# The norm of the odd token tiles ahead of the first expert layer: applied by GpSimd instead of ScalarE

## The chip, the cores and the metric

The kernel runs on one core of a Trainium2 chip. The metric is the device time of one execution in microseconds (us), as the median of several runs. Matrix products run on TensorE (PE in the profile), elementwise work on VectorE (DVE), ScalarE (ACT) and GpSimd (POOL), and DMA is issued by SyncE (SP) and, where it is indirect, by GpSimd. The engines run side by side, each through its own list of instructions in order, and wait for each other by semaphores.

## What is computed

The whole program is a small tower of two blocks on 16 sequences of 129 tokens with 512 channels. A tokenizer makes the tokens; then come a gated scan, a first mixture of experts (8 experts, two of them for each token, and a shared expert), a gated linear attention, and a second mixture of experts, each as `h = h + layer(layernorm(h))`. The change lies at the layernorm ahead of the first mixture of experts:

```python
def _layernorm(x, axis=-1, eps=1e-05):
    m = jnp.mean(x, axis=axis, keepdims=True)
    v = jnp.var(x, axis=axis, keepdims=True)
    return (x - m) / jnp.sqrt(v + eps)
...
h = h + _L0_ffn_ref(_layernorm(h, axis=-1), ...)
```

## The kernel before, in words

Tokens stand in 17 tiles (`T`): 16 of 128 rows, and tile 16 with the 16 first tokens of the sequences. `hb` holds `h`, `xn` the normalized tokens. Both are kept in SBUF as 128 partitions by 17 tiles by 512 values in float32.

A layernorm has three steps. While the layer before ends, VectorE takes the statistics of each tile (`take_stats`, line 516). `norm.solve` (line 524) makes mean and variance of all tiles and then the inverse deviation by a few instructions of 17 values each (lines 550 to 560). Last comes the apply, one instruction for each tile, which the even and odd tiles do in different ways:

- even tiles: VectorE, `norm.apply` (line 562, instruction on line 565), a tensor_scalar that subtracts the mean and multiplies by the inverse deviation, both read as a column with one value for each partition. It raises the semaphore `xr`.
- odd tiles: ScalarE, an activation `Identity` with scale `rstd` and bias `nmr` (line 1554). It raises `xr_odd`. For this VectorE makes `nmr = -mean * rstd` in one more instruction (line 1230), and ScalarE waits for it through the norm's semaphore (line 1565).

Behind the apply every tile goes through the same steps, in a pipeline over four PSUM banks. TensorE transposes it by four matmuls with the identity (`turn_tile`, line 576; called in line 1681), as soon as its apply is done and its bank is free again. ScalarE copies the transposed tile into `xnT`, rounded (`turned_out`, line 584). VectorE makes the rest by a difference of PSUM and that copy into `xnL` (`lo`, line 1239). A bank is free again when both are done. After each second group of four tiles TensorE makes the router's scores of 512 tokens (`scores`, line 1668), and the last two groups of scores wait for the copy and the difference of all 17 tiles. Routing, and the first block of the shared expert, follow.

The order on each engine is written out by hand. VectorE does the applies of tiles 0 and 2, then for each tile j the apply of tile j + 3 (where that is even) and the difference of tile j; behind tile 3 comes a small difference for the router's weights (line 1257). ScalarE does the applies of tiles 1 and 3, then for each tile j the copy of j and the apply of tile j + 4 (where that is odd); behind tile 3 comes the rounding of the router's weights (line 1575), behind tile 16 the rounding of the first shared weights (line 1561). GpSimd's list for this layer begins in line 1493 with the wait for the routing (`ROUTED`); its work there is indirect DMA. SP stores the normalized rows to HBM (lines 1089 and 1090) once it has seen all applies through `xr` and `xr_odd`, and then loads the next shared weights (`shared(1)`) when the first ones have been split.

GpSimd does elementwise work in other places, which show its prices: products of two tensors in the tokenizer (lines 408 and 411), sums in the scan (lines 753 and 758), and products in the attention (line 2072).

The variable `made` is `None` for the first expert layer alone; the second one's norm is applied in another way, which the change leaves as it is.

Of the kernel before, what the change touches and what calls it, by code (L numbers as in the profile page):

```python
# [11 lines left out]
ALU = mybir.AluOpType  # L12
ACT = mybir.ActivationFunctionType
# [9 lines left out]
T = NB + 1  # L23
# [48 lines left out]
def is_first(i):  # L72
    return isinstance(i, int) and i == 0
# [395 lines left out]
def tile_rows(t):  # L469

    return NB if isinstance(t, int) and t == T - 1 else P
# [438 lines left out]
def ffn_layer(nc, sem, sb, ps, d, dram, g, name, F, NSH, before, xr, made, split_w, beside=None):  # L910
# [8 lines left out]
    hb, ident, norm = g.h, g.ident, g.norm  # L919
    xn = Arena(g.low).take(T, D)  # L920
# [41 lines left out]
    sg, m1, m2, wt = a.take(T), a.take(T), a.take(T), a.take(2, T)  # L962
# [29 lines left out]
    if split_w:  # L992
# [1 line left out]
        raw_in, part_st = g.weights_loaded, g.parts_stored  # L994
        R0, S0 = TOK_LOADED, TOK_STORED
        phr, plr, txl, thl = sem("expert_part_hi"), sem("expert_part_lo"), sem("rowsT_lo_ready"), sem("e_hiddenT_lo_ready")
    nmr, solved, xr_odd, X0 = m1, [], g.xn_by_scalar, T // 2
    g_in, G0 = g.rows_gathered, 16 * (NTILE // DEEP) if split_w else 0
    xg_of = [xg[:, 0], xg[:, 1], hb[:, 0, :], hb[:, 1, :]]
    ey_of = [ey[:, 0], ey[:, 1], hb[:, 2, :], hb[:, 3, :]]  # L1000
# [34 lines left out]
    def chunk_of(c):  # L1035

        return (P, KW) if c < KD else (P, full * D) if c == KD else (FR[-1], D)
# [188 lines left out]
    def vector(v):  # L1226
        if made is None:
            norm.solve(v)
            c = norm.chain(v)
            c.put(v.scalar_tensor_tensor(out=nmr, in0=norm.mv[:, :, 0], scalar=-1.0, in1=norm.rstd, op0=ALU.mult, op1=ALU.mult))  # L1230
            norm.closed(c)
            solved.append(norm.count)

        def lo(t, u):
# [39 lines left out]
        c = norm.chain(v)  # L1274
# [216 lines left out]
            body(t, t % DEEP)  # L1491

    def gpsimd(p):
        p.wait_ge(rt, ROUTED)
        p.wait_ge(zs, 16)
        p.wait_ge(sgm, 1)

        def scatter(n):
            t, j = divmod(n, 2)
            r = tile_rows(t)  # L1500
            p.indirect_dma_start(out=slots, out_offset=bass.IndirectOffsetOnAxis(ap=pos_u[0:r, j, t:t + 1], axis=0),  # L1501
                                 in_=tab_u[0:r, t, j, :], in_offset=None).then_inc(scat if n < SCATS else yst[n - SCATS], 16)

        def beside_adds(n):

            p.wait_ge(acc, T - AHEAD + n)
            scatter(n)

        if split_w:
            for n in range(T):  # L1510
                beside_adds(n)
            rest = list(range(T, 2 * T))
            for n in range(NE * CHUNKS):
                x = n % SLOTS
                rows, w = chunk_of(n % CHUNKS)
                p.wait_ge(phr, n + 1)
                p.tensor_tensor(part[0:rows, x, 1, 0:w], raw[0:rows, x, 0:w], part[0:rows, x, 0, 0:w], ALU.subtract).then_inc(plr, 1)  # L1517
                for k in rest[:3]:
                    scatter(k)
                rest = rest[3:]  # L1520
        else:
            for n in range(2 * T):
                beside_adds(n)
        p.wait_ge(xs, 4 * 16)
        p.wait_ge(ix, 16)
        p.wait_ge(rp, T + 1)

        for t in range(NTILE + LAG):
            if t < NTILE:
                if t >= DEEP:  # L1530
                    p.wait_ge(tx, t - DEEP + 1)
                elif t == 2:
                    p.wait_ge(xs, 5 * 16)
                p.indirect_dma_start(out=xg_of[t % DEEP], out_offset=None, in_=xd,  # L1534
                                     in_offset=bass.IndirectOffsetOnAxis(ap=idx_u[:, t, 0:1], axis=0)).then_inc(g_in[t % DEEP], 16)
            if t >= LAG:
                o = t - LAG
                if o == 0:
                    p.wait_ge(hst, 16 * NQ)
                before_it = [p.value_load(landed[0:1, x, o:o + 1], min_val=Y0, max_val=Y0 + 16 * (NTILE // DEEP)) for x in range(DEEP)]  # L1540
                p.wait_ge(eyr, o + 1)
                for x in range(DEEP):
                    p.wait_ge(yst[x], before_it[x])
                p.indirect_dma_start(out=hd, out_offset=bass.IndirectOffsetOnAxis(ap=idx_u[:, o, 0:1], axis=0),
                                     in_=ey_of[o % DEEP], in_offset=None, compute_op=ALU.add).then_inc(yst[o % DEEP], 16)

    def scalar(s):
        def turn(t, u):
            s.wait_ge(turned, t + 1)
            turned_out(s, ps[:, u, :], xnT, t).then_inc(tev, 1)  # L1550

        def ready(t):
            if made is None and t % 2 and t < T:
                s.activation(xn[:, t, :], hb[:, t, :], ACT.Identity, bias=nmr[:, t:t + 1], scale=norm.rstd[:, t:t + 1]).then_inc(xr_odd, 1)

        def split(b, u):

            s.wait_ge(w_in, 32 * (b + 1))
            if not (isinstance(b, int) and b < 2):
                s.wait_ge(dn, b * T - T)  # L1560
            s.activation(whl[:, u, 0], wraw, ACT.Copy).then_inc(whr, 1)


        if made is None:
            s.wait_ge(norm.sem, solved[0])
        ready(1)
        ready(3)

        def quarter(q):
            for j in range(4):  # L1570
                turn(4 * q + j, j)
                ready(4 * q + j + 4)
            if is_first(q):
                s.wait_ge(r_in, 7 * 16)
                s.activation(wrh, wr, ACT.Copy).then_inc(wrr, 1)

        for q in range(NQ):
            quarter(q)
# [73 lines left out]
    def tensor(t):  # L1652
# [181 lines left out]
        expert_down(NTILE - 1, 1, weights_of(NTILE - 1))  # L1834

    return sync, vector, gpsimd, scalar, tensor, stored, ed


# [540 lines left out]
def tower(nc, d, out):  # L2379
    with ExitStack() as ctx:  # L2380
# [18 lines left out]
        tok = tokenizer(nc, sem, sb, ps, d, h0, g.h, h_in, [*g.weights_loaded, g.parts_stored[0]], g.parts_stored[1:])  # L2399
        scan = scan_layer(nc, sem, sb, ps, d, h_in, g, g.scratch_at)  # L2400
        ffn0 = ffn_layer(nc, sem, sb, ps, d, dram, g, "ffn0", 256, 4, scan[5], xn_ready[0], None, False, lambda sp: gla[6](sp))
        gla = gla_layer(nc, sem, sb, ps, d, dram["h"], h_in, H_LOADED, g, lambda sp: sp.wait_ge(ffn0[6], NTILE), (ffn0[6], NTILE), ffn0[5], xn_ready[1], gla_rest)
        ffn1 = ffn_layer(nc, sem, sb, ps, d, {**dram, "h": out}, g, "ffn1", 352, 11, lambda sp: sp.wait_ge(gla[5], 5), xn_ready[1], gla_rest, True)
        block = ctx.enter_context(nc.Block())

# [120 lines left out]
```

## Time and profile before

| What | Value |
|---|---|
| Median of three runs | 1501.57 us (1500.65 to 1503.5) |
| Time of the profiled execution | 1504.54 us |
| Span of that execution (what the trace covers) | 1502.8 us |
| Mean granted TensorE clock in it | 0.965 of full speed |
| Busy: TensorE, weight loads | 1338.1 us (89%), 1040.0 us (69%) |
| Busy: VectorE, ScalarE, GpSimd | 815.6 us (54%), 387.2 us (26%), 473.5 us (32%) |

Times in the rows below are microseconds from the start of the span; durations are in microseconds where nothing else is said. L565 is line 565 of the kernel. The program's names of tiles in SBUF are those of larger areas: `held` has `h` and the norm's columns, `moe_xn` the normalized tokens, `moe_rounded` the transposed ones. PE is busy in this profile while a matmul is in its pipeline, so that matmuls overlap; a run of them is read by its starts.

### The profile page before, as it was taken

To read this page: it belongs to the slowest core of one execution; us is meant where nothing else is said; L and a number is where in the kernel's file an instruction comes from. 1 tells how busy PE (TensorE), PEld (TensorE's weight loads), DVE (VectorE), ACT (ScalarE), POOL (GpSimd) and SP (SyncE) were. 2 spreads that over 40 slices of the span, in tenths; PEclk is the share of its full clock that TensorE was granted. 3 is DMA by queue.
4 is the path that set the end of the run, shared out by engine and by line. 5 is a ranking of instruction groups with operands and counts; after the bars stand their busy time and mean duration, and the time that the engine had idled before them with its cause. 6 is when DMAs were issued, how large, how long until landed. Compare 5 with 4: busy or idle time off the path is not lost.

```text
span 1502.8 us, 22388 instructions
## 1 busy us (share of the span) xinstructions
PE 1338.1 (89%) x6727; PEld 1040.0 (69%) x6728; DVE 815.6 (54%) x1685; ACT 387.2 (26%) x764; POOL 473.5 (32%) x343
## 2 busy tenths in 40 slices
PE   0458759999999999499998899999999989999997
PEld 0445348887444444257775788888888879999996
DVE  8976987554222222845668755555555543333332
ACT  3125052211111111333234222333323212222221
POOL 0635320541444443001211057332333223333332
PEclk9988979999999999689999999999999999999999
DMA  4670026005955554400003215656666589777433
GB/s 96 141 182 0 1 95 223 23 16 192 347 89 91 91 90 58 139 23 0 1 1 109 103 51 185 228 199 212 208 207 206 215 311 356 192 199 192 76 70 43
DMA packets 80468, 197.66 MB, mean 132 GB/s; under 512 B 12128, under 2 KB 23264, under 8 KB 76896
## 3 DMA queue, kind: packets, MB, share of 16 engines
q1 hardware_dynamic: 60304, 154.79, 30.3%
q0 software_dynamic: 20096, 42.02, 15.3%
q8 instruction: 35, 0.57, 0.2%
q14 instruction: 33, 0.27, 0.1%
HBM read 112.24 MB, written 81.02 MB: 129 GB/s over the span
## 4 chain that ended last, share of the span: by engine, by line
PE 77%; DVE 13%; issue 4%; ACT 2%; DMA 2%; POOLq 1%; POOL 0%; SPq 0%; DVEq 0%; ACTq 0%
PE ps L1657 25%; PE ps L1724 19%; PE ps L1786 9%; PE ps L2223 6%; PE ps L1812 5%; PE ps L1754 2%; PE ps L576 2%; PE ps L1800 1%; PE ps L2192 1%; DVE held L516 1%; PE ps L817 1%; PE ps L882 1%; PE ps L883 1%; PE ps L1668 1%; DVE held L1412 1%
## 5 line engine op out<-in xcount | busy, mean ns | idle before, releaser
L1724 PE MATMUL ps<-moe_rounded 128*128 128x384 f32 (+2 forms) x1800 | 374.8, 350 | 0.0
L1724 PEld LDWEIGHTS ps<-moe_rounded 128*128 128x128 f32 x1800 | 326.3, 188 | 33.3
L1412 DVE SCALAR_TENSOR_TENSOR held<-ps,moe_scratch,held 128x512 f32<-128x512 f32 (+1 forms) x255 | 187.6, 747 | 181.0 <-PE ps L1657 180.9
L1657 PE MATMUL ps<-moe_expert_parts,moe_rows_parts 128*128 (+1 forms) x1320 | 256.3, 347 | 2.6 <-DVE moe_rows_parts L1436 1.5
L1657 PEld LDWEIGHTS ps<-moe_expert_parts,moe_rows_parts 128*128 128x128 f32 (+1 forms) x1320 | 217.5, 188 | 15.6 <-issue 3.3
L1657 PE MATMUL ps<-moe_rounded 128*128 128x512 f32 (+1 forms) x765 | 216.8, 399 | 11.2 <-DVE moe_rounded L1394 10.9
L1422 DVE TENSOR_TENSOR moe_scratch<-moe_scratch,ps 128x256 f32<-128x256 f32 (+1 forms) x80 | 37.7, 472 | 235.5 <-ACT moe_scratch L1639 235.5
L1657 PEld LDWEIGHTS ps<-moe_rounded 128*128 128x128 f32 (+1 forms) x765 | 137.6, 184 | 36.8 <-DVE moe_rounded L1394 12.3
L1786 PE MATMUL ps<-moe_experts,moe_scratch 128*128 x320 | 144.1, 593 | 0.6 <-issue 0.6
L1517 POOL TENSOR_TENSOR moe_split_parts<-moe_scratch,moe_split_parts 128x704 fp32r<-128x704 f32 (+2 forms) x48 | 88.7, 1854 | 173.3 <-ACT moe_split_parts L1621 173.3
L1501 POOL DMA_INDIRECT slot_tokens<-moe_scratch x68 | 73.7, 1083 | 165.3 <-DVE held L1412 158.6
L1639 ACT ACTIVATE moe_scratch<-ps 128x256 f32<-128x256 f32 (+1 forms) x80 | 34.0, 425 | 332.0 <-PE ps L1786 193.0
L1608 ACT ACTIVATE moe_scratch<-ps 128x384 f32<-128x384 f32 (+2 forms) x75 | 38.7, 516 | 306.8 <-PE ps L1724 306.8
L1786 PEld LDWEIGHTS ps<-moe_experts,moe_scratch 128*128 128x128 f32 x320 | 57.7, 190 | 58.8 <-issue 58.8
L2223 PE MATMUL ps<-gla_rounded 128*128 128x512 f32 x384 | 96.0, 407 | 1.9 <-ACT moe_scratch L2139 1.9
L463 PE MATMUL ps<-sb 128*64 128x128 f32 x512 | 33.5, 290 | 63.4 <-DVE sb L395 56.2
L2223 PEld LDWEIGHTS ps<-gla_rounded 128*128 128x128 f32 x384 | 73.6, 195 | 18.4 <-issue 3.0
L576 PE MATMUL ps<-held,moe_xn 128*128 128x128 f32 (+1 forms) x268 | 40.0, 295 | 48.3 <-DVE moe_xn L565 41.5
L1812 PE MATMUL ps<-moe_experts,moe_scratch 128*128 x160 | 75.4, 593 | 1.1 <-DVE moe_scratch L1444 1.1
L576 PEld LDWEIGHTS ps<-held,moe_xn 128*128 128x128 f32 (+1 forms) x268 | 33.7, 154 | 61.6 <-issue 33.3
L463 PEld LDWEIGHTS ps<-sb 128*64 128x64 f32 x512 | 30.5, 146 | 65.8 <-POOL sb L411 56.6
L1534 POOL DMA_INDIRECT held<-xn_rows,moe_scratch x40 | 39.3, 983 | 94.7 <-PE ps L1754 53.8
(327 smaller groups left out, 1666.8 us busy)
## 6 DMA issues: line engine op xcount, KB each, us to landing
moe_expert_parts<-expert_parts SPq DMA_DIRECT2D x8, 3840.0 KB, 13.3
expert_parts<-moe_split_parts SPq DMA_DIRECT2D x32, 704.0 KB, 3.7
moe_scratch<-in_ffn_gate_up SPq DMA_DIRECT2D x32, 352.0 KB, 5.0
xn_rows<-moe_xn SPq DMA_DIRECT2D x2, 4096.0 KB, 13.3
moe_experts<-in_ffn_gate_up SPq DMA_DIRECT2D x8, 1024.0 KB, 11.0
expert_parts<-moe_split_parts SPq DMA_DIRECT2D x8, 1024.0 KB, 4.6
moe_scratch<-in_ffn_sh_gate_up SPq DMA_DIRECT2D x15, 512.0 KB, 3.4
tokens<-sb SPq DMA_DIRECT2D x32, 128.0 KB, 3.1
```

The lines of the kernel that those rows point to most:

```text
L463: mm = t.matmul(ps[half, 2 * u + b, h * TJ:(h + 1) * TJ], ub[:, u, hh, :], rhs[:, u, hh, :], start=(n == 0), stop=(n == 1))
L576: ins = t_eng.transpose(ps_bank[:, k * r:(k + 1) * r], xn[0:r, t, k * P:(k + 1) * P], ident[0:r, 0:r])
L1412: v.scalar_tensor_tensor(out=hb[0:rows, t, :], in0=ps[0:rows, ADDED[t % 3], :], scalar=sg[0:rows, t:t + 1], in1=hb[0:rows, t, :], op0=ALU. ...
L1501: p.indirect_dma_start(out=slots, out_offset=bass.IndirectOffsetOnAxis(ap=pos_u[0:r, j, t:t + 1], axis=0), in_=tab_u[0:r, t, j, :], in_off ...
L1517: p.tensor_tensor(part[0:rows, x, 1, 0:w], raw[0:rows, x, 0:w], part[0:rows, x, 0, 0:w], ALU.subtract).then_inc(plr, 1)
L1534: p.indirect_dma_start(out=xg_of[t % DEEP], out_offset=None, in_=xd, in_offset=bass.IndirectOffsetOnAxis(ap=idx_u[:, t, 0:1], axis=0)).the ...
L1608: s.activation(unit_sil(u, m), unit_banks(u, m)[0], ACT.Silu).then_inc(silr, 1)
L1657: mm = t.matmul(out, lhs(k, x), rhs(k, y), start=(k == 0 and i == 0), stop=(k == ks - 1 and i == 2))
L1724: mm = t.matmul(unit_banks(u, m)[j], weights(k, x, j), xT[y][:, k, unit_cols(m)], start=(k == 0 and i == 0), stop=(k == KD - 1 and i == 2))
L1786: mm = t.matmul(ps[:, u, 0:2 * F], xgT[:, u, k], exg(e, k, 0, 2 * F), start=(k == 0), stop=(k == KD - 1))
L1812: mm = t.matmul(ps[:, 6 + u, :], ehT[0:FR[f], u, f, :], exd(e, f, FR[f]), start=(f == 0), stop=(f == NF - 1))
L2223: mm = t.matmul(out[0:r], xT[:, j % 2, x, k, 0:r], w[:, y, k, :], start=(k == 0 and i == 0), stop=(stop and k == KD - 1 and i == 2))
```

## The change

For the first expert layer, the instruction that makes `nmr` goes, ScalarE's eight applies of the odd tiles and its wait for the norm go, and GpSimd gets eight `norm.apply` (the instruction that VectorE uses for the even tiles), in the order of the tiles, ahead of its waits for the routing. It waits for the norm once. The semaphore that says that an odd tile is done stays the same, and so do those who wait for it.

```diff
-    nmr, solved, xr_odd, X0 = m1, [], g.xn_by_scalar, T // 2
+    solved, xr_odd, X0 = [], g.xn_by_scalar, T // 2
...
     def vector(v):
         if made is None:
             norm.solve(v)
-            c = norm.chain(v)
-            c.put(v.scalar_tensor_tensor(out=nmr, in0=norm.mv[:, :, 0], scalar=-1.0, in1=norm.rstd, op0=ALU.mult, op1=ALU.mult))
-            norm.closed(c)
             solved.append(norm.count)
...
     def gpsimd(p):
+        if made is None:
+            p.wait_ge(norm.sem, solved[0])
+            for t in range(1, T, 2):
+                norm.apply(p, xn, hb, t).then_inc(xr_odd, 1)
         p.wait_ge(rt, ROUTED)
...
-        def ready(t):
-            if made is None and t % 2 and t < T:
-                s.activation(xn[:, t, :], hb[:, t, :], ACT.Identity, bias=nmr[:, t:t + 1], scale=norm.rstd[:, t:t + 1]).then_inc(xr_odd, 1)
-
...
-        if made is None:
-            s.wait_ge(norm.sem, solved[0])
-        ready(1)
-        ready(3)
-
         def quarter(q):
             for j in range(4):
                 turn(4 * q + j, j)
-                ready(4 * q + j + 4)
```

## Rows read from the trace of the kernel before

**Rows 1.** The page, the chain that ended last: shares of the span by engine.

```profile
PE 77%; DVE 13%; issue 4%; ACT 2%; DMA 2%; POOLq 1%; POOL 0%; SPq 0%; DVEq 0%; ACTq 0%
```

**Rows 2.** The same chain from 200 to 222 us: start, length, engine, output, line.

```profile
202.53 0.18 DVE moe_scratch L1230
...
203.22 1.98 PE ps L576 x8
...
205.83 0.70 ACT moe_xn L1554
...
208.25 0.66 PE ps L576 x4
...
208.94 0.63 PE ps L576 x4
...
215.01 1.75 PE ps L576 x16
...
219.63 2.20 PE ps L1668 x16
```

**Rows 3.** Windows: busy PE, PEld, DVE, ACT, POOL; PE's clock, DMA share, GB/s.

```profile
203.00:206.20 3.20, 2.98 (x14) 2.98 (x15) 1.82 (x5) 2.83 (x5) 0.00 (x0) 0.50 0.00 0
206.20:209.00 2.80, 2.04 (x17) 1.56 (x16) 2.50 (x6) 2.80 (x7) 0.00 (x0) 1.00 0.00 0
209.00:219.60 10.60, 9.96 (x64) 6.51 (x65) 9.85 (x18) 8.81 (x17) 0.00 (x0) 1.00 0.13 48
```

**Rows 4.** VectorE's waits from 204.9 to 219.6 us: total, times, longest.

```profile
DVE moe_rounded L1239 <- ACT moe_rounded L584: 2.3, 5, 1.4
```

**Rows 5.** Timeline of GpSimd, 180 to 262 us: its first work behind the stretch.

```profile
256.37 1.15 POOL L1501 DMA_INDIRECT slot_tokens<-moe_scratch  x1 [58.97 <-DVE held L1412]
```

**Rows 6.** Groups of ScalarE, 202.4 to 219.6 us: busy, mean ns, idle before.

```profile
L1554 ACT ACTIVATE moe_xn<-held,moe_scratch 128x512 f32<-128x512 f32 x8 | 6.5, 822 | 12.3 <-DVE moe_scratch L1230 12.3
```

**Rows 7.** Line 576 up to 206.04 us: ns min/median/max, first and last start.

```profile
L576 PE MATMUL ps<-held,moe_xn x13: 421/421/475, 203.2 to 205.8; 128*128 128x128 f32 x13
```

**Rows 8.** Timeline of ScalarE, 205.9 to 208.2 us: the copies of tiles 2 and 3.

```profile
206.43 1.07 ACT L584 ACTIVATE moe_rounded<-ps 128x512 fp32r<-128x512 f32 x2
```

**Rows 9.** Timeline of VectorE, 202.5 to 206.2 us: the applies of tiles 0 and 2.

```profile
202.63 1.00 DVE L565 TENSOR_SCALAR moe_xn<-held 128x512 f32<-128x512 f32 x2
```

**Rows 10.** Line 565, 748.4 to 749 us: ns min/median/max of two applies.

```profile
L565 DVE TENSOR_SCALAR moe_xn<-held x2: 537/1030/1524, 748.0 to 748.5; 128x512 f32<-128x512 f32 x2
```

**Rows 11.** Groups of VectorE, 202.4 to 219.6 us.

```profile
L1239 DVE TENSOR_TENSOR moe_rounded<-ps,moe_rounded 128x512 fp32r<-128x512 f32 (+1 forms) x17 | 10.9, 658 | 2.3 <-ACT moe_rounded L584 2.3
```

**Rows 12.** Groups of GpSimd by form, 40 to 200 us.

```profile
L758 POOL TENSOR_TENSOR held<-sb,held 128x512 f32<-128x512 f32 x9 | 11.1, 1270 | 25.8 <-ACT sb L810 25.8
L411 POOL TENSOR_TENSOR sb<-sb 128x512 f32<-128x512 f32 x8 | 8.5, 1066 | 0.0
```

**Rows 13.** Line 2072 on GpSimd, whole span: ns min/median/max.

```profile
L2072 POOL TENSOR_TENSOR moe_xn<-moe_scratch x17: 1270/1287/2869, 676.7 to 802.1; 128x512 f32<-128x512 f32 x16, 16x512 f32<-16x512 f32 x1
```

**Rows 14.** Timeline at 748.2 us: GpSimd's operation beside the applies of rows 10.

```profile
748.20 1.53 POOL L2072 TENSOR_TENSOR moe_xn<-moe_scratch 128x512 f32<-128x512 f32 x1 [6.45 <-DVE moe_scratch L1999]
```

**Rows 15.** Timeline at 699.2 us: GpSimd, and VectorE right behind it.

```profile
699.22 1.29 POOL L2072 TENSOR_TENSOR moe_xn<-moe_scratch 128x512 f32<-128x512 f32 x1 [6.83 <-DVE moe_scratch L1999]
699.26 1.28 DVE L551 TENSOR_SCALAR held<-held 128x4 int32<-128x4 int32 x1
```

**Rows 16.** Timeline at 716.6 us: GpSimd behind four applies of VectorE.

```profile
716.63 2.87 POOL L2072 TENSOR_TENSOR moe_xn<-moe_scratch 128x512 f32<-128x512 f32 x1 [7.55 <-DVE moe_scratch L1999]
```

**Rows 17.** Timeline at 802 us: two differences of VectorE beside GpSimd.

```profile
801.95 1.28 DVE L1239 TENSOR_TENSOR moe_rounded<-ps,moe_rounded 128x512 fp32r<-128x512 f32 x2
802.11 1.27 POOL L2072 TENSOR_TENSOR moe_xn<-moe_scratch 128x512 f32<-128x512 f32 x1 [4.63 <-DVE moe_scratch L1999]
```

**Rows 18.** Windows: 260 to 300 us, in the shared expert; columns as in rows 3.

```profile
260.00:300.00 40.00, 40.00 (x197) 34.95 (x196) 21.14 (x31) 7.31 (x12) 20.71 (x20) 1.00 0.07 21
```

## The prediction

> **What bounds the kernel now.** The page's chain of work that ended last comes first: TensorE carries 77% of it, VectorE 13%, ScalarE 2%, GpSimd almost nothing [rows 1]. The change acts in one short stretch, so the next view is the same chain between 200 and 222 us [rows 2]. It shows the norm's solution ending in line 1230, the first apply on VectorE (line 565), and from 203.22 us a mostly unbroken run of TensorE: transposes (line 576) and router scores (line 1668). Only at one place do the other engines carry it: from 205.83 to 208.25 us the chain goes through ScalarE's apply of tile 5 (0.70 us), ScalarE's copy of tile 2, and then VectorE's difference of tile 2 and apply of tile 6. From 208.25 to 219 us it is TensorE again. The stretch ends at 219.63 us, when the last scores start; they need the last copy and the last difference of all 17 tiles.
>
> The windows then show how much room the other engines have [rows 3]. From 209 to 219.6 us TensorE is busy 9.96 of 10.60 us, VectorE 9.85 and ScalarE 8.81. So this stretch has three engines near their limit, and the one on the chain leads by little. VectorE's waits between 204.9 and 219.6 us come to 2.3 us, of which the longest, 1.4, lies ahead of tile 0 [rows 4]: behind tile 0 it has 0.9 us in hand over 14.6 us. GpSimd has nothing at all there, and its next work comes at 256.37 us after 58.97 us of idling [rows 5].
>
> **What is removed.** ScalarE loses eight applies of 0.82 us [rows 6]. That is 6.6 us of work, but only tile 5's is on the path. Thirteen matmuls start evenly from 203.22 to 205.84 us and take 0.42 us each [rows 7], so the twelfth, tile 2's last, ended at 206.04 us, while ScalarE came to its copy at 206.43 [rows 8]; without the apply it comes at once, which is worth 0.39 us there. Behind 208.25 us ScalarE's time is given back to nobody, since TensorE and VectorE set the pace. VectorE loses the 17-element instruction of line 1230; the first apply started 0.1 us behind it, at 202.63 [rows 9], so 0.1 us at the start is saved, of which TensorE passes on part. Together I take -0.45 us. The wait for the norm only changes its engine.
>
> **What is added: eight applies on GpSimd.** The trace of before has no such operation on that engine. From below it is bounded by VectorE's price for the same work, 0.54 us (the shorter of two in [rows 10]); less I exclude, since a two-tensor operation of 128x512 takes VectorE 0.66 us [rows 11] and GpSimd 1.07 us or more. From above it is bounded by two passes, one for the subtraction and one for the product, at the price of a 128x512 two-tensor operation, 1.07 us [rows 12]: 2.1 us. Two-tensor operations of that size take 1.07 us (line 411) or 1.27 us (line 758) here, and the new one reads one tensor instead of two; I take 1.1 us, near the lower of these rows. Both ends are kept for the range.
>
> In the Trainium skill, GPSIMD Engine Reference, section 3.1, a best case of 769 ns is given for a loop over 512 elements with one input. No run here shows it; by that figure (an estimate for this instruction) the sum below would come to about 0 instead of +1.0 us.
>
> At 1.1 us the odd tiles are no bottleneck. GpSimd starts at about 202.6 us and needs, with what it waits itself, some 1.2 us a tile: tile 1 is there at 204.0, tile 3 at 205.2, tile 5 at 206.4, tile 7 at 207.7, tile 15 at about 212.2. TensorE took tile 1 at 204.1, tile 3 at 205.84 (the thirteenth matmul), tile 7 at 208.94 and tile 15, the last of four in the run from 215.01 us, at about 216.1 us [rows 2].
>
> **What GpSimd meets.** GpSimd and VectorE do not run side by side on such operations. At 748.20 us GpSimd started a 128x512 operation of line 2072, usually 1.29 us [rows 13, 14]; VectorE's apply behind it took 1.52 us instead of 0.54 [rows 10], so it waited 0.98 us. At 699.22 us GpSimd started the same, and VectorE's 4-element line 551, issued 0.04 us later, took 1.28 us, as long as GpSimd [rows 15]. The other way round, GpSimd's operation at 716.63 us took 2.87 us, 1.58 us more than usual, behind four applies of VectorE [rows 16]. But two differences of line 1239 beside a GpSimd operation at 802.11 us took 1.28 us for both, their usual pace [rows 17]. So of VectorE's work in the stretch, the nine applies and the small line 1257 (two SBUF inputs; it stands for the likelier, waiting, case) are exposed, and the 17 differences are not.
>
> The Trainium skill (SBUF — State Buffer, section "Who interferes with whom") states it as an exclusive lock: a tensor_scalar in a two-port mode, or an operation with two SBUF inputs, and a GpSimd instruction block each other fully, and whoever comes first keeps the ports for its whole instruction. The trace agrees (1.52 against 0.54 us); without this rule the sum would end at -0.45 us, with it at +1.0 us, so the rule speaks against this change.
>
> **The sum.** GpSimd works from 202.6 to about 212.2 us without a pause. Into this fall, behind tile 0's difference, VectorE's applies of tiles 4, 6, 8 and 10 and line 1257: five operations, the last one doubtful; call it 4.3. Each finds GpSimd somewhere in its instruction, so it waits between 0 and 0.85 us (0.98 scaled by 1.1 over 1.29), 0.45 us in the mean: 1.9 us. Tile 2's apply also waits, but is not needed before 204.9 us. VectorE's room takes some of it: of its 0.9 us, about 0.4 us lies where it can be used, the rest ahead of ScalarE's copies at the end. So -0.45 + 1.9 - 0.4 = +1.0 us at 219.63 us. From there the delay is passed on: the scores, the routing and the first shared block follow one another, and TensorE is busy for 40.00 of the 40 us from 260 us on [rows 18]. The bounds of this case are -0.4 us (the operations happen to fit) and +2.6 us (they meet badly).
>
> Queues: on GpSimd the eight applies stand ahead of its waits for the routing, and end over 40 us before that wait does [rows 5]. SP waits for the odd applies before it stores the normalized rows; the last even apply, tile 16's, comes later than GpSimd's last, so this store moves with VectorE, by about 1 us, and no transfer on the chain starts earlier or later by itself.
>
> The profiled execution took 1504.54 us (span 1502.8 and 1.7 around it), 3.0 us above the median of the three runs. Against its own time the sum is 1505.5 us, against the median **1502.6 us**. A measurement of this kernel can tell about 0.2%, or 3 us, from no change: the three runs alone spread over 2.9 us.
>
> **Rivals.**
> - *GpSimd is quick or seldom in the way.* If one apply takes 0.54 to 0.8 us, GpSimd is through by about 210 us and meets tiles 4, 6 and line 1257 alone, at 0.3 us each; 0.9 - 0.45 - 0.4 is about 0, and -0.45 us if they miss each other. For it: one input instead of two. Against it: no GpSimd row of this size is under 1.07 us [rows 12]. Time 1501.1 to 1501.6, say 1501.3 us.
> - *GpSimd becomes the pace of the odd tiles* (slower). Tile 15 must be ready at about 216.1 us, 13.5 us behind GpSimd's start, so it decides from 1.69 us a tile, waits included, or about 1.5 us for the instruction; each further 0.1 us costs 0.8 us. At 2.1 us and 0.2 us of waits, less 0.05 us of overlap, eight tiles end at 220.6 us: +4.5 us, 1506.1 us. For it: two operations with a column operand each, on an engine not seen doing them. Against it: two inputs cost 1.07 to 1.27 us.
> - *Every meeting costs a whole instruction.* If GpSimd's next instruction always gets in first, five of VectorE's wait 0.98 us each: 4.9 - 0.45 - 0.4 = +4.0 us, 1505.6 us. For it: the row of 1.52 us. Against it: at 716.63 us VectorE got in four times [rows 16].
>
> **How the numbers follow.** The forecast has 0.60, the quick GpSimd 0.19, the slow one 0.11, the full waits 0.07; 0.03 is left for a gain that I can't name. The first two stay within 3 us, so no change has 0.79; the two slow ones make 0.18 slower, the rest 0.03 faster. TensorE's clock adds a little to the range: it stood at 0.50 of full speed until 206.2 us and at 1.00 behind it [rows 3], after 2.98 of 3.20 us of work, and a late tile 1 could shift that step. The range goes from 1500.2 (the quick case less 0.9 us, by which the lowest run lies under the median) to 1505.6 us (full waits and most of the slow GpSimd).
>
> **What would show it.** Right: GpSimd's eight applies at 1.0 to 1.3 us, back to back from 202.6 to about 212 us; three to five of VectorE's applies at 0.7 to 1.5 us instead of 0.54 in that time; ScalarE's copy of tile 2 within 0.1 us of TensorE; the last scores at about 220.6 instead of 219.63 us, as measured from the norm's last instruction. Wrong: applies of VectorE all at 0.54 us, a tile waited for from GpSimd (TensorE idle before an odd tile), or the stretch no longer while the end moves.

## The result, and the profile after

| | Before | After |
|---|---|---|
| Median of 19 runs each | 1502.25 us (1500.65 to 1505.66) | 1506.48 us (1503.77 to 1509.92) |
| Time of the profiled execution | 1504.54 us (span 1502.8) | 1506.53 us (span 1504.7) |
| Norm's last instruction (line 560) ends, to start of the last scores | 17.13 us | 20.87 us |

The ratio of the times is 1.0026, with an interval of 1.0019 to 1.0034: 2.9 to 5.1 us slower, 3.9 us in the middle. The stretch that the change edits grew by 3.74 us in the profiled executions, which lies in that interval, so the loss is born there. Its two ends are the end of line 560 and the first matmul of the scores that need all 17 tiles; they are used for every kernel below, because the time at which the norm ends moves by some us from execution to execution (199.1 to 202.5 us). Of before, the first end is in its timeline:

```profile
202.32 0.18 DVE L560 SCALAR_TENSOR_TENSOR held<-held 128x17 f32<-128x17 f32 x1
```

and the second at 219.63 us [rows 2]. After, the page's chain of work that ended last has a share for GpSimd where it had none [rows 1], and from 199 to 222 us the same chain (start, length, what) reads as follows. (From line 1230 on the lines are lower than before: 1239 is 1236 now, 1257 is 1254, 1668 is 1659.)

```profile
PE 77%; DVE 13%; issue 4%; ACT 2%; DMA 2%; POOL 1%; POOLq 1%; SPq 0%; DVEq 0%; ACTq 0%
```

```profile
199.73 0.19 DVE held L560
199.92 0.09 issue
200.01 13.09 POOL moe_xn L565 x6
213.10 0.04 issue
213.15 0.66 PE ps L576 x4
213.80 1.86 PE ps L1659 x8
...
216.14 1.09 ACT moe_rounded L584 x2
...
217.26 0.66 PE ps L576 x4
```

Where before had TensorE from 208.25 us on, six applies of GpSimd in a row carry the path for 13.09 us. Only then does TensorE come, with tile 11. GpSimd sets the end too, though the chain names ScalarE's copies ahead of tile 15's transposes (217.26 us). These copies, which end at 217.23 us, are of tiles 12 and 13, and tile 15 only needs the bank of tile 11, whose copy had ended at 214.44 us and whose difference at 216.79 us. What came last for it was its own apply: the source view of line 565 (min, median, max in ns, first and last start) and the timeline show eight of GpSimd's back to back until 217.21 us, and the weight load of tile 15 waiting for them:

```profile
L565 DVE TENSOR_SCALAR moe_xn<-held x9: 524/540/939, 199.9 to 217.4; 128x512 f32<-128x512 f32 x8, 16x512 f32<-16x512 f32 x1
L565 POOL TENSOR_SCALAR moe_xn<-held x8: 2065/2074/2354, 200.0 to 215.1; 128x512 f32<-128x512 f32 x8
```

```profile
200.01 17.20 POOL L565 TENSOR_SCALAR moe_xn<-held 128x512 f32<-128x512 f32 x8 [5.20 <-DVE held L560]
...
217.26 0.42 PEld L576 LDWEIGHTS ps<-held,moe_xn 128*128 128x128 f32 x4 [0.52 <-POOL moe_xn L565]
```

GpSimd's apply takes 2.07 us, four times VectorE's 0.54 us. The last of eight ends 17.30 us behind the norm. From there to the last scores it is 3.57 us: the transposes of tiles 15 and 16, one group of scores between them, and tile 16's copy and difference. Before, tile 15's transposes, the last four of the sixteen from 215.01 us [rows 2], led the last scores by about as much, 3.5 us. So the sum 17.30 + 3.57 = 20.87 us is the measured stretch.

The waits from 199 to 221 us (total, times, longest) confirm it: TensorE and its weight loads now wait for GpSimd, and ScalarE, freed of its applies, waits for TensorE (13.8 of its 23.0 us lie ahead of tile 0's copy, 9.2 behind it).

```profile
ACT moe_rounded L584 <- PE ps L576: 23.0, 11, 13.8
...
PEld ps L576 <- POOL moe_xn L565: 4.3, 6, 1.2
...
PE ps L576 <- POOL moe_xn L565: 2.1, 4, 0.8
```

The windows show the same, and TensorE's clock:

```profile
199.91:203.60 3.69, 2.29 (x10) 1.90 (x11) 2.52 (x4) 0.62 (x2) 3.59 (x2) 0.50 0.00 0
203.60:207.80 4.20, 3.84 (x17) 3.04 (x16) 3.37 (x6) 2.48 (x5) 4.20 (x3) 0.50 0.00 0
207.80:220.78 12.98, 11.02 (x69) 6.87 (x68) 10.42 (x18) 6.66 (x13) 9.41 (x5) 1.00 0.15 55
```

From 207.80 us on, TensorE is busy for 11.02 of 12.98 us, where it had 9.96 of 10.60 [rows 3]. The step from 0.50 to 1.00 of full speed (1.2 to 2.4 GHz) came 7.9 us behind the norm instead of 3.7. Here TensorE waits for GpSimd at the odd tiles anyway, and the sum above leaves no room for a cost of the late step; in some kernels below it costs time.

What GpSimd meets can be read pair by pair in the timeline, in short windows so that the instructions stand apart:

```profile
202.36 2.06 POOL L565 TENSOR_SCALAR moe_xn<-held 128x512 f32<-128x512 f32 x1
202.93 0.54 DVE L565 TENSOR_SCALAR moe_xn<-held 128x512 f32<-128x512 f32 x1
...
204.42 2.25 POOL L565 TENSOR_SCALAR moe_xn<-held 128x512 f32<-128x512 f32 x1
205.66 0.54 DVE L565 TENSOR_SCALAR moe_xn<-held 128x512 f32<-128x512 f32 x1
...
213.07 2.07 POOL L565 TENSOR_SCALAR moe_xn<-held 128x512 f32<-128x512 f32 x1
213.25 0.87 DVE L565 TENSOR_SCALAR moe_xn<-held 128x512 f32<-128x512 f32 x1
...
215.13 2.07 POOL L565 TENSOR_SCALAR moe_xn<-held 128x512 f32<-128x512 f32 x1
215.24 0.94 DVE L565 TENSOR_SCALAR moe_xn<-held 128x512 f32<-128x512 f32 x1
```

VectorE's apply waits where it comes 0.18 or 0.11 us into GpSimd's: less its own 0.54 us, it got going at 213.58 and 215.64 us, 0.51 us into GpSimd's instruction both times. The one that came 0.57 us into it took 0.54 us, so it did not wait at all. The one that came at 1.24 us did not wait either; there GpSimd's took 2.25 instead of 2.07 us. The same at 207.98 us, 1.33 us into GpSimd's: no wait, and GpSimd's took 2.32 us. Runs 1 and 6 below repeat the first part (apart from the first instruction of each, which itself began behind an apply of VectorE): nine applies that came 0.10 to 0.38 us into such an instruction got going 0.49 to 0.50 us into it, and three that came 0.64 to 0.66 us into it did not wait. So the port is free for VectorE from about 0.5 us into the instruction, and at 1.33 us it still is. It is not free to the end: by the two instructions that grew, GpSimd wanted the port again about 1.6 us into its own (an estimate: the apply's end, less the growth). No apply came later than 1.33 us, so what VectorE would wait there is not shown. VectorE's excess over 0.54 us is 1.1 us in all nine applies, from those of tiles 2, 12 and 14.

In the Trainium skill, the SBUF — State Buffer page, section "Who interferes with whom", has whoever comes first keep the ports for its whole instruction. Line 2072 came near to that [rows 14]: the apply got going 1.27 us into GpSimd's 1.53 us. The pair at 202.36 and 202.93 us does not agree, and for this instruction the measurement decides.

### The profile page after: what moved, and what is told of

Same layout as the page of the kernel before. It is cut to its first block, busy times and chain, and to the rows that moved or that the text cites. A ratio compares the mean times of both kernels' runs of the same rounds, so it can differ in the third digit from the quotient of the medians.

```text
span 1504.7 us, 22387 instructions
## 1 busy us (share of the span) xinstructions
PE 1338.6 (89%) x6727; PEld 1041.1 (69%) x6728; DVE 817.2 (54%) x1684; ACT 382.0 (25%) x756; POOL 490.6 (33%) x351
## 4 chain that ended last, share of the span: by engine, by line
PE 77%; DVE 13%; issue 4%; ACT 2%; DMA 2%; POOL 1%; POOLq 1%; SPq 0%; DVEq 0%; ACTq 0%
PE ps L1648 25%; PE ps L1715 20%; PE ps L1777 9%; PE ps L2214 6%; PE ps L1803 5%; PE ps L1745 2%; PE ps L576 2%; PE ps L1791 1%; PE ps L2183 1%; DVE held L516 1%; PE ps L882 1%; PE ps L883 1%; PE ps L817 1%; DVE held L1409 1%; PE ps L2271 1%
```

## The experiments

Three theories were put against each other. **P**, the price: an apply costs GpSimd 2.07 us, so GpSimd paces the odd tiles and TensorE waits for it. **L**, the meetings: the loss comes from VectorE and GpSimd keeping each other from the port. **C**, the clock: the loss comes from TensorE's later step to full clock. Each kernel's stretch (from line 560's end to the last scores) is told beside its time, since times of single executions scatter by more than most differences here. Diffs are against the kernel after, except where it says before; an edit that brings line 1230 (`nmr`) back is marked so.

**1. ScalarE keeps tiles 1 and 3.** Line 1230 is back; GpSimd has the six later tiles, with a semaphore of its own.

```diff
+    by_pool = [5, 7, 9, 11, 13, 15]
...
-            for t in range(1, T, 2):
-                norm.apply(p, xn, hb, t).then_inc(xr_odd, 1)
+            for t in by_pool:
+                norm.apply(p, xn, hb, t).then_inc(xr_pool, 1)
...
+            if made is None and t in by_scalar:
+                s.activation(xn[:, t, :], hb[:, t, :], ACT.Identity, bias=nmr[:, t:t + 1], scale=norm.rstd[:, t:t + 1]).then_inc(xr_odd, 1)
```

> ScalarE applies tiles 1 and 3, GpSimd tiles 5 to 15; nothing is left out. The stretch is counted from the end of line 560 to the start of the last scores: 17.13 us before, 20.86 us after the change. Theory P (GpSimd's apply of 2.07 us paces the odd tiles): here GpSimd has tile 5 ready 2.2 us behind the norm, tile 7 at 4.2, tile 15 at 12.5 us, each before TensorE wants it (4.4, 6.4, 13.6 us), so nothing waits for GpSimd; the stretch is 16.5 to 17.2 us, the whole kernel within 1 us of the kernel before, most likely 0.4 us faster. Theory L (VectorE's waits for GpSimd's port are what costs): six of eight GpSimd instructions are still there, so about six eighths of the loss stay: stretch 19 to 20 us, 2 to 3 us slower than before. Theory C (TensorE's late step to full clock costs): the early tiles come from ScalarE as before, the step comes at 3.7 us behind the norm as before, and all of the loss goes; C and P give the same here and differ in x2.

Stretch 17.62 us (199.06 to 216.68), 3.25 us shorter than after. Ratio to before 0.9993 (0.9984 to 1.0002). With two tiles of lead, GpSimd is done 12.75 us behind the norm and no longer waited for, though its instruction is no faster:

```profile
L565 DVE TENSOR_SCALAR moe_xn<-held x9: 525/726/936, 199.2 to 213.7; 128x512 f32<-128x512 f32 x8, 16x512 f32<-16x512 f32 x1
L565 POOL TENSOR_SCALAR moe_xn<-held x6: 2063/2063/2357, 199.2 to 209.7; 128x512 f32<-128x512 f32 x6
```

So six such instructions fit and eight do not. The stretch is still above the expected 16.5 to 17.2 us. What is left over before's 17.13 us, 0.5 us, goes with VectorE's applies, whose median is 0.73 instead of 0.54 us and through which this run's chain goes from 201.57 to 208.74 us: the meetings exist, and they are small.

**2. GpSimd only subtracts the mean.** The multiplication by the inverse deviation is left out in the odd tiles.

```diff
-                norm.apply(p, xn, hb, t).then_inc(xr_odd, 1)
+                p.tensor_scalar(xn[:, t, :], hb[:, t, :], norm.mv[:, t, 0:1], None, ALU.subtract).then_inc(xr_odd, 1)
```

> As the kernel after the change, but GpSimd only subtracts the mean: the multiplication by the inverse deviation is left out for the odd tiles. Theory P, with an instruction that makes two passes: one operation costs 0.9 to 1.2 us instead of 2.07, GpSimd stays ahead of TensorE, and the stretch is 16.7 to 18.3 us (17.13 before, 20.86 after), the kernel 0.4 us faster to 1.2 us slower than before; this is the case that the prediction forecast. Theory L: as many meetings as after the change, so the stretch stays over 19 us. If the price is that of the operands and not of the operations, the instruction stays over 1.5 us and the stretch over 18.5 us.

```profile
201.38 13.15 POOL L1494 TENSOR_SCALAR moe_xn<-held 128x512 f32<-128x512 f32 x8 [5.19 <-DVE held L560]
```

One operation costs GpSimd 1.55 us undisturbed (1.66 us median), not half of 2.07 and not the expected 0.9 to 1.2. Eight end 13.25 us behind the norm, and TensorE waits for GpSimd only once, at tile 1. The stretch is 17.75 us (201.29 to 219.04), 3.1 us shorter than after, with the meetings as they were: VectorE's excess is 1.1 us, the same as after. Ratio 0.9989 (0.9979 to 0.9999). The same excess beside a stretch that is 3.1 us shorter speaks against L. So does the clock against C: TensorE's step to 1.00 came late here too, 6.52 us behind the norm, and the stretch is short. (This instruction keeps VectorE out in its later part as well: applies that came 1.07 and 1.10 us into it waited until 1.30 us.)

**3. No meetings: ScalarE takes the even tiles.** Line 1230 is back; VectorE has no applies at all.

```diff
-            if made is None and t % 2 == 0:
-                norm.apply(v, xn, hb, t).then_inc(xr, 1)
+            pass
...
+            if made is None and t % 2 == 0 and t < T:
+                r = tile_rows(t)
+                s.activation(xn[0:r, t, :], hb[0:r, t, :], ACT.Identity, bias=nmr[0:r, t:t + 1], scale=norm.rstd[0:r, t:t + 1]).then_inc(xr, 1)
```

> GpSimd applies the odd tiles as after the change; the even tiles go from VectorE to ScalarE, so VectorE has no apply left in the stretch and meets GpSimd at one small instruction only. Nothing is left out. Theory P: GpSimd's eight instructions take 2.07 us each, all alike, and tile 15 is ready 16.6 us behind the norm (17.3 after the change); the stretch is 19.9 to 20.6 us, 3 us longer than before. Theory L: without meetings the loss is gone, stretch 17 to 17.6 us.

GpSimd's instruction takes the same time with no apply of VectorE beside it, and the chain is GpSimd from the norm to tile 15:

```profile
L565 POOL TENSOR_SCALAR moe_xn<-held x8: 2062/2064/2083, 200.9 to 215.3; 128x512 f32<-128x512 f32 x8
```

```profile
200.64 0.19 DVE held L560
...
200.93 16.49 POOL moe_xn L565 x8
217.46 0.66 PE ps L576 x4
...
220.99 2.21 PE ps L1672 x16
```

Stretch 20.17 us (200.82 to 220.99), ratio 1.0021 (1.0012 to 1.0031). With every meeting of two applies taken away, 3.04 of the 3.74 us stay; the other 0.70 us is the 0.71 us by which GpSimd's work shrank, from 17.20 to 16.49 us. P holds; beside it L is worth 0.7 us, and only as far as the meetings lengthen GpSimd's own instructions.

**4. Seven forms of GpSimd's instruction.** As in 3, with the odd tiles done by: the apply (tiles 1, 15), one operation (3), both operations with constants (5), one with a constant (7), two halves of 256 columns (9), a copy (11), multiply then add with columns (13). Most tiles thus miss part of the norm.

```diff
+            norm.apply(p, xn, hb, 1).then_inc(xr_odd, 1)
+            p.tensor_scalar(xn[:, 3, :], hb[:, 3, :], mean(3), None, ALU.subtract).then_inc(xr_odd, 1)
+            p.tensor_scalar(xn[:, 5, :], hb[:, 5, :], 0.25, 0.5, ALU.subtract, ALU.mult).then_inc(xr_odd, 1)
...
+            p.tensor_copy(xn[:, 11, :], hb[:, 11, :]).then_inc(xr_odd, 1)
+            p.tensor_scalar(xn[:, 13, :], hb[:, 13, :], inv(13), nmr[:, 13:14], ALU.mult, ALU.add).then_inc(xr_odd, 1)
```

> GpSimd applies the odd tiles and ScalarE the even ones, so that VectorE is out of GpSimd's way; each odd tile gets another form of GpSimd's instruction, and most are not normalized rightly (mean or scale left out). Measured so far: two operations with columns 2.06 us undisturbed, one operation with a column 1.55. If the price is a base and 0.51 us for each operation: tile 3 (one, column) 1.55, tile 7 (one, constant) 1.55, tile 5 (two, constants) 2.06, the halves of tile 9 (two, columns, 256 wide) 1.1 each, tile 11 (copy) 1.04, tile 13 (multiply, then add, columns) 2.06 us. If the columns are what costs, the constants are cheaper: tile 5 about 1.0 and tile 7 about 1.0 us.

GpSimd's timeline, in the order of the tiles (line 565 is the apply):

```profile
201.80 2.08 POOL L565 TENSOR_SCALAR moe_xn<-held 128x512 f32<-128x512 f32 x1 [5.41 <-DVE moe_scratch L1230]
203.87 1.55 POOL L1497 TENSOR_SCALAR moe_xn<-held 128x512 f32<-128x512 f32 x1
205.41 1.92 POOL L1498 TENSOR_SCALAR moe_xn<-held 128x512 f32<-128x512 f32 x1
207.30 1.48 POOL L1499 TENSOR_SCALAR moe_xn<-held 128x512 f32<-128x512 f32 x1
208.79 1.21 POOL L1500 TENSOR_SCALAR moe_xn<-held 128x256 f32<-128x256 f32 x1
...
211.16 0.60 POOL L1502 COPY moe_xn<-held 128x512 f32<-128x512 f32 x1
211.76 0.76 POOL L1503 TENSOR_SCALAR moe_xn<-held,moe_scratch 128x512 f32<-128x512 f32 x1
```

Column or constant matters little (2.08 and 1.92, 1.55 and 1.48 us), and half the columns still cost 1.21 us, so some 0.34 us does not shrink with them (2 x 1.21 - 2.08, an estimate from two widths). What matters is the operations: multiply then add, two operations with two columns, takes 0.76 us, half of what one subtraction takes. The expected price, a base and 0.51 us for each operation, thus missed for the copy (1.04 us) and for multiply then add (2.06 us). The kernel ran once, at 1503.56 us.

**5. GpSimd for tile 5 alone.** As 1, with `by_pool = [5]`: the one apply of ScalarE that was on the path.

> GpSimd applies tile 5 alone, ScalarE the other odd tiles; nothing is left out. This is the one apply of ScalarE that lay on the chain of before. Theory P: GpSimd is done 2.4 us behind the norm, long before tile 5 is wanted (4.4), and meets VectorE's apply of tile 2 alone, which is not urgent; ScalarE copies tile 2 at once, 0.39 us sooner; stretch 16.6 to 17.0 us (17.13 before), a gain of about 0.03% that the total can't show. If the prediction's gain of 0.45 us is not there: 17.1 us or more.

```profile
205.25 1.12 ACT L584 ACTIVATE moe_rounded<-ps 128x512 fp32r<-128x512 f32 x2 [0.26 <-PE ps L576]
```

The shortest stretch of all, 16.79 us (201.67 to 218.46). ScalarE's copy of tile 2 starts 3.58 us behind the norm, 3.93 before [rows 8]; the gain of 0.34 us is what this copy no longer waits. VectorE met GpSimd once, at tile 2, for 0.29 us. The time is not to be told from before: 0.9998 (0.9989 to 1.0007).

**6. Before, with GpSimd beside it.** The kernel before keeps all its applies; GpSimd does its eight as well, into a buffer that nobody reads; VectorE waits for the eight only behind the last scores. It holds the meetings and not the pace.

```diff
+            p.wait_ge(norm.sem, solved[0] - 1)
+            for t in range(1, T, 2):
...
+                p.tensor_scalar(ey[:, t // 2 % 2, :], hb[:, t, :], norm.mv[:, t, 0:1], norm.rstd[:, bass.ds(t, 1)], ALU.subtract, ALU.mult).then_inc(g.h_ready, 1)
```

> The kernel before, and beside it GpSimd's eight applies into a buffer that nobody reads; all 17 tiles come from VectorE and ScalarE as before. This shows GpSimd's presence without its pace. Theory P: VectorE's applies wait 0 to 0.4 us each, 1.5 us together as in the run with tiles 1 and 3 on ScalarE, and the stretch is 17.5 to 18.4 us (17.13 before, 20.86 after the change): a sixth to a third of the loss. Theory L (the meetings cost the loss): 20 to 21 us.

```profile
199.27 16.76 POOL L1501 TENSOR_SCALAR moe_scratch<-held 128x512 f32<-128x512 f32 x8 [5.21 <-DVE held L560]
```

```profile
L565 DVE TENSOR_SCALAR moe_xn<-held x9: 537/833/941, 199.3 to 214.1; 128x512 f32<-128x512 f32 x8, 16x512 f32<-16x512 f32 x1
```

VectorE's applies lose 2.0 us in all, of which the stretch gets 0.9: 18.03 us (199.16 to 217.19) against 17.13. None waits longer than about 0.4 us (0.941 less 0.537). Ratio 1.0004 (0.9995 to 1.0014). This is L by itself, with GpSimd at work through the whole stretch: a quarter of the loss.

**7. Half the columns.** As 1, with all eight odd tiles: GpSimd applies columns 256 to 511, ScalarE 0 to 255.

```diff
+                p.tensor_scalar(xn[:, t, 256:512], hb[:, t, 256:512], norm.mv[:, t, 0:1], norm.rstd[:, bass.ds(t, 1)], ALU.subtract, ALU.mult).then_inc(xr_pool, 1)
...
+                s.activation(xn[:, t, 0:256], hb[:, t, 0:256], ACT.Identity, bias=nmr[:, t:t + 1], scale=norm.rstd[:, t:t + 1]).then_inc(xr_odd, 1)
```

> Each odd tile is shared: GpSimd applies columns 256 to 511, ScalarE columns 0 to 255; nothing is left out. GpSimd's instruction should be at about 1.1 us, which is the price that the prediction took for the whole tile. Theory P: tile 15 is ready 9 to 10 us behind the norm, GpSimd paces nothing, and the stretch is 17.0 to 18.2 us, between the kernel before (17.13) and the prediction's sum (18.1). Theory L: eight instructions, eight meetings, stretch over 19 us.

At 1.21 us each undisturbed (1.38 to 1.50 us for the three that met VectorE's applies), near the price that the forecast took, GpSimd's eight end 10.45 us behind the norm, and TensorE waits for them once, at the start, for 0.2 us. Stretch 17.33 us (201.40 to 218.73), VectorE's excess 0.42 us, ratio 0.9993 (0.9984 to 1.0003).

**8. The same function, multiplied first.** GpSimd computes x * rstd + nmr, with line 1230 back, which is what ScalarE did.

```diff
-                norm.apply(p, xn, hb, t).then_inc(xr_odd, 1)
+                p.tensor_scalar(xn[:, t, :], hb[:, t, :], norm.rstd[:, t:t + 1], nmr[:, t:t + 1], ALU.mult, ALU.add).then_inc(xr_odd, 1)
```

> As after the change, eight odd tiles on GpSimd, but as a product with the inverse deviation and a sum with -mean times that (VectorE's small instruction for that column comes back); the same function, nothing is left out. The run of forms gave 0.76 us for this pair of operations, against 2.06 for subtract and multiply. Theory P: GpSimd is done 6.4 us behind the norm and paces nothing; it meets at most three of VectorE's applies; stretch 16.6 to 17.2 us (17.13 before, 20.86 after the change). Theory L: at least half of the eight meetings stay, 19 us or more. If the stretch is short, the change's loss is the price of its pair of operations.

```profile
201.20 6.87 POOL L1497 TENSOR_SCALAR moe_xn<-held,moe_scratch 128x512 f32<-128x512 f32 x8 [5.40 <-DVE moe_scratch L1230]
...
204.00 1.02 DVE L565 TENSOR_SCALAR moe_xn<-held 128x512 f32<-128x512 f32 x1
```

```profile
204.10:207.44 3.34, 3.34 (x17) 3.16 (x17) 3.34 (x7) 2.44 (x6) 3.34 (x5) 0.50 0.00 0
207.44:218.25 10.81, 10.15 (x67) 6.71 (x66) 9.79 (x18) 6.10 (x13) 0.63 (x1) 1.00 0.13 49
```

Eight applies take 6.87 us instead of 17.20, the stretch is 17.37 us (200.88 to 218.25), 3.50 us shorter than after, and the ratio to before is 0.9994 (0.9985 to 1.0003). One changed pair of operations gives back all of the loss that can be measured. It missed its expected stretch of 16.6 to 17.2 us: TensorE is now at work without a pause (3.34 of 3.34 us) but at 0.50 of full speed until 6.56 us behind the norm, 2.8 us longer than before, and one meeting of 0.48 us (the apply of 1.02 us) remains. The one gain of the change, at ScalarE's copy, does not come through.

**9. GpSimd applies all 17 tiles**, with multiply and add; VectorE and ScalarE apply none.

```diff
+            for t in range(T):
+                r = tile_rows(t)
+                p.tensor_scalar(xn[0:r, t, :], hb[0:r, t, :], norm.rstd[0:r, t:t + 1], nmr[0:r, t:t + 1], ALU.mult, ALU.add).then_inc(xr_odd if t % 2 else xr, 1)
```

> GpSimd applies all 17 tiles with the pair of 0.76 us; VectorE and ScalarE apply none; nothing is left out. GpSimd's tile n is ready 0.3 + 0.75 (n + 1) us behind the norm: tile 4 at 4.1, tile 16 at 13.1 us, close behind TensorE's wish at tiles 4 and 5 (4.0 and 4.4 us) and ahead of it from tile 6 on. VectorE has room and meets GpSimd at one small instruction. Theory P: stretch 16.3 to 17.0 us, the shortest of all; if GpSimd's early tiles are late, 17.2 us.

```profile
L1497 POOL TENSOR_SCALAR moe_xn<-held,moe_scratch x17: 758/764/767, 201.5 to 213.5; 128x512 f32<-128x512 f32 x16, 16x512 f32<-16x512 f32 x1
```

Seventeen in 12.76 us, with no apply of VectorE to meet, and still 17.64 us (201.15 to 218.79), above the expected 16.3 to 17.2 us, and 0.9994 (0.9985 to 1.0004). Tile 0's transposes start later (1.14 us behind the norm, 0.73 in 8) and the clock rises 6.76 us behind the norm. Neither VectorE's nor ScalarE's applies were what TensorE waited for.

**10. Pairs of operations.** As 4, with eight pairs in the odd tiles, so that most tiles do not hold the norm: multiply and add; add and multiply; multiply; add; multiply and subtract; multiply twice; add twice, all with columns; multiply and add with constants.

```diff
+            p.tensor_scalar(xn[:, 1, :], hb[:, 1, :], norm.rstd[:, 1:2], nmr[:, 1:2], ALU.mult, ALU.add).then_inc(xr_odd, 1)
+            p.tensor_scalar(xn[:, 3, :], hb[:, 3, :], norm.mv[:, 3, 0:1], norm.rstd[:, 3:4], ALU.add, ALU.mult).then_inc(xr_odd, 1)
+            p.tensor_scalar(xn[:, 5, :], hb[:, 5, :], norm.rstd[:, 5:6], None, ALU.mult).then_inc(xr_odd, 1)
...
```

> A look at prices again with VectorE out of the way (even tiles on ScalarE); the odd tiles get eight pairs of operations and most are not normalized rightly. If multiply then add is a pair of its own (one pass), tile 1 and tile 15 (multiply, add; columns and constants) take 0.7 to 0.8 us and all others over 1.4: tile 3 (add, multiply) 1.9 to 2.1, tile 5 (multiply) and tile 7 (add) 1.5, tile 9 (multiply, subtract), tile 11 (multiply, multiply) and tile 13 (add, add) 1.9 to 2.1 us. If it is the subtraction that is slow, tiles 3, 5, 7, 11 and 13 take 0.6 to 0.8 us, and tile 9 alone takes 2 us.

```profile
201.58 0.77 POOL L1495 TENSOR_SCALAR moe_xn<-held,moe_scratch 128x512 f32<-128x512 f32 x1 [5.41 <-DVE moe_scratch L1230]
202.34 0.77 POOL L1496 TENSOR_SCALAR moe_xn<-held 128x512 f32<-128x512 f32 x1
203.09 1.57 POOL L1497 TENSOR_SCALAR moe_xn<-held 128x512 f32<-128x512 f32 x1
204.65 1.57 POOL L1498 TENSOR_SCALAR moe_xn<-held 128x512 f32<-128x512 f32 x1
206.22 2.07 POOL L1499 TENSOR_SCALAR moe_xn<-held 128x512 f32<-128x512 f32 x1
208.29 0.75 POOL L1500 TENSOR_SCALAR moe_xn<-held 128x512 f32<-128x512 f32 x1
209.03 2.08 POOL L1501 TENSOR_SCALAR moe_xn<-held 128x512 f32<-128x512 f32 x1
211.09 0.61 POOL L1502 TENSOR_SCALAR moe_xn<-held 128x512 f32<-128x512 f32 x1
```

Neither order nor columns nor the number of operations sorts them, and neither of the two expected patterns came out. Three pairs are quick (0.75 to 0.77 us with columns: multiply-add, add-multiply, multiply-multiply; 0.61 us for multiply-add with constants); the single operations (1.57 us), both pairs with a subtraction (multiply-subtract here, subtract-multiply in 4), and add-add (2.07 to 2.08 us) are slow. That the price hangs on the pair is shown; why these three are quick stays open. The kernel ran once, at 1500.44 us.

## Why the prediction was wrong

The forecast was a loss of 1.0 us; 3.9 us came about, and by the mechanism of its slow rival, GpSimd as the pace of the odd tiles, which had a chance of 0.11. One of the prediction's own signs of being wrong came too: TensorE stands idle before odd tiles and waits for GpSimd.

*What bounds the stretch.* The forecast called it TensorE with VectorE and ScalarE close behind. The runs agree: taking ScalarE's applies away (8), or VectorE's as well (9), made the stretch no shorter, though in both the late step of the clock adds to it; in 8 the chain is TensorE from 201.61 us on.

*What is removed.* The 0.39 us at ScalarE's copy of tile 2 is real: 5 shows 0.35 us there and 0.34 us at the end of the stretch. After the change nothing of it can be seen, because TensorE waits for GpSimd at the odd tiles.

*The price of GpSimd's apply: the step that failed.* The forecast bounded it by 0.54 and 2.1 us and took 1.1, by the rows of two-tensor operations [rows 12], with the argument that the new operation reads one tensor instead of two. It measured 2.07 us (2.06 in 3, where VectorE made no applies), nearly the upper end. The reasoning from inputs to price is what fell: a single subtraction of one input takes 1.55 us, a product of two tensors 1.07 us. The upper bound, two passes of a 1.07 us operation, was close by chance and not by mechanism, since one pass alone takes 1.55 us. With the measured pace in that rival, the sum comes out: eight tiles in 17.20 us, against 13.5 us from GpSimd's start to TensorE's need of tile 15, are +3.7 us; the stretch grew by 3.74. The rival had said +4.5 us because it reckoned 2.25 us a tile with what GpSimd waits, where 2.15 us was measured (17.20 / 8). Its point of decision, 1.69 us a tile, fits 2 and 7: at 1.29 us a tile (10.34 / 8) GpSimd is hardly waited for, at 1.64 us (13.15 / 8) only at tile 1, and at 2.15 us it sets the time.

The Trainium skill, GPSIMD Engine Reference, section 3.1, gives 769 ns as the best case of a loop over 512 elements. Multiply-add agrees with it (0.76 us undisturbed in 8 and 9); for the pair that the change uses the runs show 2.07 us.

*What GpSimd meets: a second term, mis-sized.* That VectorE waits for GpSimd is so; how long and where was not as forecast. The forecast let VectorE wait for up to 0.85 us of an instruction, as line 2072 showed [rows 14], and came to 1.9 us of waits at five operations: the applies of tiles 4, 6, 8 and 10 and the small line. In the changed kernel these four applies did not wait at all (0.53 to 0.54 us); those of tiles 2, 12 and 14 did, 1.1 us in all and 0.4 us at most for each, since the port is free again 0.51 us into the instruction. The small line 1254 (1257 before), taken as the likelier, waiting, case, did wait: 0.59 us at 206.87 us, 0.22 us into GpSimd's, against 0.18 us in 8. In 6, where GpSimd ran through the whole stretch, it was 2.0 us of waits and 0.9 us of stretch; the forecast's terms for this, without ScalarE's gain, are 1.9 - 0.4 = 1.5 us. And in 7, where GpSimd's instruction came near the forecast's price and ScalarE kept half of its work, the waits were 0.42 us and the stretch 0.20 us longer than before's. So at its own price, too, the forecast's +1.0 us would have been too much, as far as 7 shows it. The rival of whole-instruction waits is excluded: none was seen on this instruction.

*Queues.* As forecast, GpSimd's applies end 40.32 us ahead of its first indirect DMA (257.52 us), and SP's store of the rows follows VectorE's last apply (217.90 us), at 217.93 us; it came 18.0 us behind the norm instead of 14.8, so it moved by 3.2 us where about 1 was expected, since the whole pipeline was late.

*Passing on.* The forecast had a delay of the last scores reach the end undiminished. 3.74 us of stretch and 3.9 us (2.9 to 5.1) of time agree, and so do 3.04 us and a ratio of 1.0021 (1.8 to 4.7 us) in 3.

*TensorE's clock.* The forecast saw that its step could shift. It did, by 4.1 us after, and by 2.7 to 3.3 us in 2, 3, 7, 8 and 9; it stayed at 3.6 to 3.8 us behind the norm in 1, 5 and 6, as before. In 8, the 32 matmuls that transpose the first eight tiles took 6.58 us in a row; in 5, with the early step, the same work took 6.01 us (202.39 to 208.40 us), waits for VectorE included. The 0.57 us between them are what keeps the stretch of 8 over that of 5. So the late step is worth some 0.6 us in 8 (an estimate from these two runs), and C does not give the 3.74.

*What stays open.* The stretch of 1, 2 and 8 is 0.2 to 0.6 us longer than before's, and their medians lie 1.2 to 2.1 us under the medians of before that they were measured beside; only for 2 does the interval (0.9979 to 0.9999) leave 1 out. The profiled executions of these kernels differ outside the stretch by more than that, for instance by how long TensorE's clock stands at 0.50 behind 300 us (60.9 us in before's profile, 51.7 us in that of 8), so no gain is claimed for them. What decides between an early and a late step of the clock was not settled either.

## What to carry to other kernels

Before an elementwise step is moved to GpSimd, time the very instruction there, with its operations: the same norm written as multiply-add took 0.76 us and as subtract-multiply 2.07 us, and the two-tensor rows, at 1.07 and 1.27 us, told neither. Then compare the engine's pace, instruction by instruction, with the time at which the last consumer needs its last tile; here the point at which GpSimd becomes the pace, 1.69 us a tile, was worked out from the trace of before, and the runs at 1.64 and 2.15 us a tile fall on the sides that it says; what was missing was the price. An engine that is relieved away from the critical path gives nothing back: ScalarE lost eight applies, and all that could be gained by it was one copy's wait of 0.35 us.

## What had not been expected of the hardware

A GpSimd tensor_scalar of 128x512 float32 costs from 0.61 to 2.08 us by its operations. With columns: 0.75 to 0.77 us for multiply-add, add-multiply and multiply-multiply, 1.55 to 1.57 us for one operation, 2.06 to 2.08 us for subtract-multiply, multiply-subtract and add-add. Two operations can thus be half as dear as one of them. While the slow pair, subtract-multiply, runs on GpSimd, VectorE's applies wait only until about 0.5 us into it; those that came 0.57 to 1.33 us into it did not wait, and at 1.24 and 1.33 us GpSimd's own instruction grew by 0.18 and 0.25 us instead.
